# Padding transfers of the routed rows moved from the SP queue to POOL's own queue

### Which function is being tuned?

```python
x = x + attn(layernorm(x), ...)      # x is (8, 256, 256), 16 heads of 16, causal, softmax
x = x + ffn(layernorm(x), ...)

# ffn, x as (2048, 256)
probs = jax.nn.softmax(x @ gate_w.T, axis=-1)          # 64 experts
topk_w, topk_idx = jax.lax.top_k(probs, 8)
combine = (one_hot(topk_idx, 64) * topk_w[..., None]).sum(axis=1)
for e in range(64):
    g, u = x @ w13[e, :128].T, x @ w13[e, 128:].T
    out += combine[:, e:e + 1] * ((silu(g) * u) @ w2[e].T)
```

### What does the change do?

SP no longer issues padding. POOL issues 20 padding transfers once it has split the weights, before it makes `xb`; after `xb`, it issues two more each time a pair of heads is done, for the first 22 pairs. It waits for all 64 before its first scatter, as before.

```diff
-FILLS = (6, 14, 6, 14, 6, 12, 6)
+FIRST_FILLS, STEP_FILLS = 20, 2
@@ sync
-            sp.wait_ge(s_padrow, 1)
-
-            def fill(first, n):
-
-                with sp.Fori(first, first + n) as e:
-                    sp.dma_start(routed[bass.ds(e * REG, CAP), :].rearrange("(p t) d -> p (t d)", p=PT),
-                                 pad_rows[0:PT, :, :].rearrange("p t d -> p (t d)")).then_inc(prefill_done, 16)
@@ sync
-            firsts, peeled = [sum(FILLS[:i]) for i in range(len(FILLS))], len(FILLS) // 2
-            fill(0, FILLS[0])
             parts_out(0)
             stacks(0, 0)
             stacks(0, 1)
-            for b in range(peeled):
-                fill(firsts[2 * b + 1], FILLS[2 * b + 1])
-                parts_out(b + 1)
-                stacks(b + 1, 0)
-                fill(firsts[2 * b + 2], FILLS[2 * b + 2])
-                stacks(b + 1, 1)
-            with sp.Fori(peeled, NB - 1) as b:
+            with sp.Fori(0, NB - 1) as b:
                 parts_out(b + 1)
                 stacks(b + 1, 0)
                 stacks(b + 1, 1)
@@ gpsimd
+            pool.wait_ge(s_padrow, 1)
+
+            def fill(first, end):
+
+                with pool.Fori(first, end) as e:
+                    pool.dma_start(routed[bass.ds(e * REG, CAP), :].rearrange("(p t) d -> p (t d)", p=PT),
+                                 pad_rows[0:PT, :, :].rearrange("p t d -> p (t d)")).then_inc(prefill_done, 16)
+
+            fill(0, FIRST_FILLS)
             pool.wait_ge(bias_ready, 1)
             pool.wait_ge(s_x0, 16)
             pool.wait_ge(s_xrest, 16)
             for b in range(NB):
                 pool.tensor_tensor(xb[:, b * QT:b * QT + QT, :], ...).then_inc(xb_ready, 1)
+            for i, e in enumerate(range(FIRST_FILLS, NE, STEP_FILLS)):
+                pool.wait_ge(s0_done, i + 1)
+                fill(e, e + STEP_FILLS)
             pool.wait_ge(prefill_done, 16 * NE)
```

### What did one profiled run look like?

One profiled execution on the slowest core, in us unless ns is written; L12 is line 12 of the kernel. 1 busy time (PEld: TensorE's weight loads), 2 busy tenths in 40 slices (PEclk: granted clock), 3 DMA queues, 4 the chain that ended last, 5 costly groups with the idle time before them and its releaser, 6 DMA issues.

```text
span 670.6 us, 13357 instructions
## 1 busy us (share of the span) xinstructions
PE 463.7 (69%) x3577; PEld 423.2 (63%) x3577; DVE 456.6 (68%) x1262; ACT 383.2 (57%) x1159; POOL 353.0 (53%) x338
## 2 busy tenths in 40 slices
PE   2377956768879798762299897899899789861000
PEld 1276846657768686641299897798889788850000
DVE  5345654848887878667378777687778777751877
ACT  2265754748778687641278776677678677730000
POOL 6320000007766446377777787877777777773000
PEclk9867877979898998885599999989899999995555
DMA  8999999999787879263699897888888788834996
GB/s 278 233 325 264 308 337 245 390 247 240 216 218 207 169 215 165 97 240 130 223 313 294 273 289 247 259 273 275 266 277 294 251 268 282 273 116 184 387 351 235
DMA packets 74560, 170.23 MB, mean 254 GB/s; under 512 B 12841, under 2 KB 38876, under 8 KB 72480
## 3 DMA queue, kind: packets, MB, share of 16 engines
q1 hardware_dynamic: 57072, 129.97, 65.7%
q0 software_dynamic: 17456, 39.89, 17.8%
HBM read 89.00 MB, written 86.17 MB: 261 GB/s over the span
## 4 chain that ended last, share of the span: by engine, by line
DMA 30%; issue 10%; DVE 9%; PE 7%; POOL 5%; ACT 2%; POOLq 1%; SPq 0%; DVEq 0%; ACTq 0%
DMA pairs<-osb,tok 23%; POOL pairs L431 4%; DMA rows<-pairs 3%; DMA xall<-pairs 2%; PE bank L661 2%; ACT pr L779 2%; POOL routed L422 1%; PE bank L511 1%; DVE osb L1157 1%; DVE xlo L1122 1%; DVE nm L989 1%; PE bank L671 1%; DMA routed<-rows,slots 1%; DVE wlo L1127 1%; PE bank L555 1%
## 5 line engine op out<-in xcount | busy, mean ns | idle before, releaser
L431 POOL DMA_INDIRECT pairs<-osb,tok x192 | 205.8, 1072 | 58.5 <-issue 55.8
L422 POOL DMA_INDIRECT routed<-rows,slots x128 | 125.5, 981 | 182.7 <-DMA routed<-pad_rows 113.4
L779 ACT ACTIVATE pr<-bank,nm 128x256 f32<-128x256 f32 (+1 forms) x256 | 103.9, 417 | 84.6 <-DVE nm L989 83.0
L989 DVE TENSOR_REDUCE nm<-bank 128x2 f32<-128x512 f32 x64 | 44.1, 690 | 70.5 <-PE bank L530 69.7
L661 PE MATMUL bank<-xhi,whi 128*128 128x336 f32 x256 | 88.2, 344 | 0.0
L661 PE MATMUL bank<-xhi,wlo 128*128 128x336 f32 x256 | 82.6, 323 | 0.0
L661 PE MATMUL bank<-xlo,whi 128*128 128x336 f32 x256 | 82.5, 322 | 0.0
L671 PE MATMUL bank<-cst,xt 112*128 112x112 f32 x384 | 51.3, 272 | 45.0 <-DVE xlo L1122 25.0
L671 PEld LDWEIGHTS bank<-cst,xt 112*128 112x128 f32 x384 | 41.2, 147 | 51.8 <-DVE xlo L1122 26.6
L856 ACT CAST hhi<-hT 128x336 fp32r<-128x336 f32 x64 | 30.3, 473 | 62.6 <-DVE hT L1141 60.0
L1122 DVE TENSOR_TENSOR xlo<-bank,xhi 128x336 fp32r<-128x336 f32 x128 | 58.6, 498 | 10.4 <-ACT xhi L833 10.3
(11 more groups left out here) (168 smaller groups left out, 1239.8 us busy)
## 6 DMA issues: line engine op xcount, KB each, us to landing
routed<-pad_rows SPq DMA_DIRECT2D x64, 462.0 KB, 11.4
xt<-routed SPq DMA_DIRECT2D x64, 462.0 KB, 4.6
wexp<-experts_dram SPq DMA_DIRECT2D x65, 384.0 KB, 3.6
xall<-pairs SPq DMA_DIRECT2D x8, 1024.0 KB, 7.0
rows<-pairs SPq DMA_DIRECT2D x8, 1024.0 KB, 7.2
q_stack<-parts SPq DMA_DIRECT2D x48, 128.0 KB
k_stack<-parts SPq DMA_DIRECT2D x48, 128.0 KB
parts<-q_parts SPq DMA_DIRECT2D x8, 512.0 KB, 4.7
```

The costliest lines, as they stand in the source:

```text
L422: pool.indirect_dma_start(out=routed, out_offset=bass.IndirectOffsetOnAxis(ap=slots[:, t, k:k + 1], axis=0), in_=rows[:, t, :], in_offset= ...
L431: pool.indirect_dma_start(out=pairs, out_offset=bass.IndirectOffsetOnAxis(ap=tok[k][0:PT, j:j + 1], axis=0), in_=osb[k][0:PT, j, :], in_of ...
L779: last = act.activation(dst[s % 2][:, h, :], src[:, h * n:(h + 1) * n], ACT.Exp, bias=nm[:, s % 2, maxima + h:maxima + h + 1], scale=1.0, ...
L989: dve.reduce_max(nm[:, s % 2, 0:2], ps_s1[s % 2][:, :].rearrange("p (h k) -> p h k", h=2), axis=AX.X, negate=True).then_inc(nm1_ready, 1)
```

### How fast was the old version?

| | before |
|---|---|
| median of 3 runs | 665.48 us (664.57 to 671.96) |
| the profiled execution's own time | 672.44 us |
| its span | 670.6 us |
| busy: PE, DVE, ACT, POOL | 463.7, 456.6, 383.2, 353.0 us |
| `routed` padding transfers | 64 of 462.0 KB, median 11.4 us from issue to landing |
| queues q1 hardware, q0 software | 65.7% and 17.8% of the 16 DMA engines' span |

### Did it help?

New time over old: 1.052, so slower.

The changed kernel takes 702.73 us (median of 4 runs, 698.07 to 707.93) against 666.39 us of the kernel before (4 runs, 664.57 to 671.96): a ratio of 1.052, with a 95% interval of 1.045 to 1.059. It is slower. The profiled execution after took 698.07 us with a span of 696.4 us, 25.8 us more than the 670.6 us before. It is the fastest of its four runs, and the profiled one before was the slowest of its four, so the two traces account for some 26 of the 36 us between the medians; the other 10 us are in no trace.

What follows compares the result with a forecast made beforehand. The prediction took the first three batches of attention to be bound by the DMA engines and one queue's order. From 665.5 us, minus 11 gained, plus 5 for the early paddings, it made about 659 us, range 648 to 676 us.

Steps and rivals of the forecast that it cites:

- Where the kernel is bound before the change: First three batches of attention: bound by DMA engines and one queue's order; PE waits 31.3 us for k_stack.
- Those slow transfers seem to leave room for a second queue: DMA engines in attention: slices with stacks alone show 118 GB/s against padding's 413 GB/s, so a second queue fits.
- 5 us for the first 20 paddings: Start of attention: 20 paddings (9.5 MB) go out at about 15 to 38 us, beside batch 0's transfers, costing 5 us.
- No stack has more than a few ahead of it: Stack loads in attention: with two paddings to a pair, each stack has at most a few paddings ahead.
- 11 us gained in batches 1 and 2: Attention batches 1 and 2: from 40.1 and 37.2 us down to about 33 us each, gaining 7 and 4 us.
- The strongest way to the other side: Attention's DMA: full engines share packet for packet, early 20 cost 10 us, nothing returns, 675 us; slower by over 1%: 0.25.
- That the rest moves along with the end of attention: After attention: its end sets the start of the experts, so the rest shifts with it; no separate size given.

### Why was the prediction wrong?

The prediction was 659 us, faster, in a range of 648 to 676 us; the time is 702.7 us.

**The main cause.** The paddings left the one queue in which their place decided what they delayed, and went into a second one that took about four fifths of the DMA engines' time beside SP's parts and stacks. Stacks can't be loaded before their parts are stored, and PE can't score before the stacks are there, so this chain is short of bandwidth just when PE waits for it. In the 5 us after the first part was issued at 19.0 us, SP's queue moved nothing to speak of (3 packets); in the 12 us from 24 us on it moved 0.75 MB instead of 1.81 MB. Keys stored at 21.6 us could be loaded only at 47.4 us, and the first scores came at 58.1 us instead of 33.9 us: 24.2 of the 30 us by which the last pair of heads is late. With the first 20 paddings back in SP's queue and the other 44 released by pairs of heads, the kernel took 695.5 us when POOL's queue had the 44 (670.7 us before) and 677.4 us when SP's queue had them (667.1 us before); that the difference is the queue's holds but for the moments at which SP could issue them. That it takes no software queue is shown by the first 20 in ACT's hardware queue: it had 78% of the engines' time, SP's 23%. Part of the 24.2 us, 3 us by my estimate, may be the later start of the first six paddings (15.3 us instead of 6.5 us).

**Where the kernel is bound before the change: right in the place, wrong in the times.** The first batches wait for parts and stacks, and PE's wait for `k_stack` is the place where the change acts. It grew from 31.3 to 58.4 us in the first 160 us. But I took 65.7, 105.8 and 143.0 us, at which SP issued the second half of a batch's stacks, for the ends of batches 0, 1 and 2. SP had just issued six paddings each time and could not come sooner. By PE's own matmuls these batches ended at 61.8, 92.5 and 134.6 us.

**"Those slow transfers seem to leave room for a second queue": wrong, and the step on which the forecast fell.** Stacks alone moved at 118 GB/s, less than a third of the padding's rate, and I read the rest as free. But these slow transfers still filled the engines' time: their share was 1.04 from 20 to 40 us before the change. With the second queue the sum of the rates rose to some 320 GB/s, and all of the gain and more went to the paddings; SP's own rate from 24 to 36 us fell from 151 to 62 GB/s (1.81 and 0.75 MB in 12 us). The Trainium skill, page "Trainium Kernel Development and Optimization", section Key Constraints, has the rule: transfers issued by SP, ACT and POOL run on the same 16 DMA engines and interleave, so issuing from several saves only the issue time. The trace agrees: from 20 to 60 us the engines moved 11.0 MB before and 11.1 MB after, with PE busy for 25.3 and 3.6 us.

**5 us for the first 20 paddings: mis-sized.** The first scores came 24.2 us late. The 20 are 9.5 MB, 23 us of the engines at 413 GB/s, and the parts and stacks of batch 0, asked for meanwhile, had about a fifth of the engines from 24 to 46 us. Alone at POOL, with the rest in SP's queue, the first 20 made the kernel 17.7 us slower. Holding them back until the stacks of batch 0 had landed took the delay from batch 0 (first scores at 34.0 us) and gave it to batch 1, at 700.3 us in all.

**"No stack has more than a few ahead of it", and 11 us gained in batches 1 and 2: wrong.** Nothing was gained, and 6 us were lost: batch 1 took 35.2 us instead of 30.7 us, batch 2 43.6 us instead of 42.1 us. Batch 1, from which 7 us were to come, took not 40.1 but 30.7 us before and had little to give. There was room in batches 2 and 3, which took 42.1 and 37.6 us against some 29 us for each later one, but with the paddings in a second queue batch 2 still began with 16.3 us from one pair to the next (14.9 us before). What counts is not how many paddings stand ahead but that later ones go in beside: two to a pair are issued every 3 to 5 us, while it takes 30 us from the store of batch 2's parts at 107.4 us to the end of its first pair. With the first 20 in their old places in SP's queue, the 44 released by pairs at POOL cost 24.8 us. The same release in SP's queue cost 10 us by the medians (677.4 us against 667.1 us); that part is not taken further apart.

**The strongest way to the other side** that the prediction named was full engines, shared packet for packet between the queues, at 675 us. Its direction was right and its price too small: 10 us for the early 20, where the first scores came 24.2 us late, and nothing lost in the later batches, where another 6 us went. Its rule of sharing is not borne out: with the first 20 in ACT's queue, paddings recorded as 2946 packets instead of 1135 left the split as it was. It deserved the larger chance, as the engines' share near 1 in the kernel before was in view.

**That the rest moves along with the end of attention** held: the last pair is 30 us later, the end of the profiled execution 25.8 us.

### What carries over to other kernels?

When the DMA engines are full, a single queue is also a means of scheduling: a transfer waits only for what was issued ahead of it. Before moving bulk transfers that nobody waits for soon to a queue of their own, find the chain that the other queue feeds and price it at the fraction of the engines that is left to it, not at the gap between its GB/s and the peak; a low rate at a full share of the engines is not room. Measure that fraction, as it hangs on what the queues carry: the paddings had 82.6% of the engines' time beside parts and stacks, and 50.9% beside paddings in SP's queue. The time at which a queue issues a transfer is also not the time at which the transfer's condition was met; take that from the engine that meets it. And when work in bulk is only moved in time, look which batch it meets next: the first 20 paddings issued by POOL at once, by POOL after the stacks of batch 0, or by ACT, with the other 44 released by pairs at POOL, made kernels that were all 28 to 36 us slower than before, the one with ACT in part because its own work stood behind the issuing.

### What was unexpected of the hardware?

- A sequencer that issues into a hardware queue was held up when the engines were shared. Three stack transfers took SP 1.3 to 1.5 us before and up to 6.7 us after; 20 paddings took ACT 36.1 us. A queue without company can do it too: with all paddings at SP, and the rows of each written apart, 14 of them took SP 20.1 us to issue, and 11.1 us in the kernel before. POOL, issuing into its software queue, kept to 0.85 us or less for each of its first 20 paddings.
- The same write of three separate rows for each partition is recorded as 224 more packets for each padding in SP's hardware queue (57,072 to 71,408 in all) and as none more in POOL's software queue (25,648 in both), although POOL's instruction for it rose from 0.52 to 0.70 us.
- In ACT's hardware queue, paddings whose three rows went to separate places (2946 recorded packets instead of 1135 in 16 us) left the split of the engines between the two queues as it was: 78.3% and 22.9% without it, 79.3% and 22.3% with it.
- Two queues that both carried paddings of one size passed equal numbers of packets, 477 in SP's hardware queue and 478 in POOL's software queue in 9 us, with about half of the engines' time each.
